# An attention and mixture-of-experts kernel: heads packed to 16 rows, scores on four row tiles, maxima subtracted by bf16 products, new engine orders

## The diff under test

**Heads without padding.** `wk`, `wq`, keys and queries have `DC` = 2 blocks of 128 columns with eight heads of 16 each. `KV` has four products for keys and two for values in one bank, `Q` is one stage of four products and one copy (two in layer 1). A tile of 32 rows then holds two heads; KB is made in two forms, each with the other head's rows at zero (as before by `C_PAIR`). The weights still arrive padded and are packed on the chip: by DVE at the start (`raw0`, a place in `wgu`), for layer 1 by POOL during the expert phase (`pack_weights1`). Layer 1's biases go through a small DRAM tensor (`load_layer1`, issued by SP in layer 0's half (1, 1)).

**Scores.** S runs on four tiles of 32 rows into four banks; one reduce over 16 sets of 120 follows each S instead of two over 8.

**Maxima.** `split` writes the maxima as a bf16 number and a bf16 remainder (two casts, two differences), `MT` transposes them as two bf16 products, ACT copies the result to `mxT` (stage `MTs`), and `ST` adds to each set of four products four bf16 ones of `sel16` (-1 in the two rows of a head) and `mxT`. `lower` is gone, and ST0 waits for `MTs`.

**Mask.** In layer 1, four bf16 products of `row16` and the mask's row stand ahead of each S group, and the exponentials take the mask as their bias from `maskT`, which a transposing DMA of 3840 single numbers loads. `kaug` and its product are gone.

**Orders.** A new role `d` is the batch three before. Of the table:

```diff
-    "Pool0": "rstd1:n xb:n rstd2:b scatter:c",
+    "Pool0": "rstd2:c xb:b rstd1:n scatter:d",
...
-    "Pool1": "rstd1:n xb:n gather:m rstd2:b scatter:c",
+    "Pool1": "rstd1:a xb:a rstd2:c gather:m scatter:d",
```

The diff, cut to its core:

```diff
+        at_role = {"d": (u - 1, 0) if s else (u - 2, 1), "a": (u, s), "b": (u, 0) if s else (u - 1, 1), "c": (u - 1, s),
...
+            def pack_weights1():
+
+                e.wait_ge(w_small1, NSMALL1)
+                e.wait_ge(w_mask, 16)
+                for i, w in enumerate((wk, wq)):
+                    e.tensor_copy(packed(w), padded(raw1[i])).then_inc(pack_s, 1)
+                for h in range(2):
+                    e.tensor_tensor(kbias[h][:], kb[:], cc(C_PAIR + h, 1).broadcast_to([P, DC]), ALU.mult
+                                    ).then_inc(pack_s, 1)
+                e.tensor_scalar(maskT[:], maskT_i[:], 0.0, MASKED * SCALE, ALU.is_gt, ALU.mult).then_inc(pack_s, 1)
...
+                    k = ps[:, 4 * s, 0:DC * LK].rearrange("p (c k) -> p c k", c=DC)
+                    for h in range(2):
+                        pair = cst[:, C_PAIR + h:C_PAIR + h + 1]
+                        if L == 0:
+                            ins = e.activation(KB[s][:, :, h, :], k, ACT.Identity, bias=zero[:, 0:1], scale=pair)
+                        else:
+                            for c in range(DC):
+                                ins = e.activation(KB[s][:, c, h, :], k[:, c, :], ACT.Identity,
+                                                   bias=kbias[h][:, c:c + 1], scale=pair)
                     ins.then_inc(sig["KB", s], 1)
...
+                def maxima_T(u, s):
+
+                    e.wait_ge(sig["MT", s], at("MT", L, u))
+                    e.activation(mxT[s][:], ps[:, 4 * s, 0:LQ], ACT.Copy).then_inc(sig["MTs", s], 1)
...
+                    masked = maskT[:, bass.ds(u * 2 + s, 1)] if L else 0.0
...
-                    row = MAXROW + 2 * r
-                    for g in range(2):
-                        top = mxp[:].rearrange("p (g h m t) -> p g t m h", g=2, h=2, t=QT)[:, g]
-                        ins = e.tensor_reduce(
-                            top[:, :, row:row + 2, :],
-                            ps[:, 4 * s + 2 * g:4 * s + 2 * g + 2, 0:4 * LK].rearrange(
-                                "p t (i h k) -> p t i h k", i=2, h=2), AX.X, ALU.max)
-                    ins.then_inc(sig["mx", s], 1)
-
-                def lower(u, s):
-
-                    e.wait_ge(sig["MT", s], at("MT", L, u))
-                    e.tensor_tensor(Q[s][:], Q[s][:], bc(ps[:, 4 * s, 0:LQ], 1, HT), ALU.add
-                                    ).then_inc(sig["QM", s], 1)
+                    e.tensor_reduce(mx[:, r].rearrange("p j t h -> p j (t h)"),
+                                    ps[:, 4 * s:4 * s + 4, 0:4 * LK].rearrange("p j (x k) -> p j x k", k=LK),
+                                    AX.X, ALU.max).then_inc(sig["mx", s], 1)
+
+                def split(u, s):
+
+                    e.wait_ge(sig["mx", s], at("mx", L, u, 2))
+                    top = mx[:].rearrange("p c j t h -> p t j h c")
+                    hi, lo = (mx16[:, :, :, 4 * i:4 * i + 4].rearrange("p t j (h c) -> p t j h c", c=DC)
+                              for i in range(2))
+                    for t in range(QT):
+                        ins = e.tensor_copy(hi[:, t], top[:, t])
+                    ins.then_inc(sig["hi", s], 1)
+                    e.wait_ge(sig["hi", s], at("hi", L, u))
+                    for t in range(QT):
+                        ins = e.tensor_tensor(lo[:, t], top[:, t], hi[:, t], ALU.subtract)
+                    ins.then_inc(sig["lo", s], 1)
 
                 def outputs(u, s):
...
+                    tiles = [slice(j * HP, (j + 1) * HP) for j in range(G)]
+                    if L == 1:
+                        for j, rows in enumerate(tiles):
+                            e.matmul(ps[:, 4 * s + j, 0:4 * LK].rearrange("p (x k) -> p x k", k=LK),
+                                     row16[rows, :], bc(mrow[s][rows, :], 1, 4), start=True, stop=False)
+                    for t in range(QT):
+                        for j, rows in enumerate(tiles):
+                            mm = e.matmul(ps[:, 4 * s + j, t * 2 * LK:(t + 1) * 2 * LK],
+                                          Q[s][rows, r, t * P:(t + 1) * P],
+                                          KB[s][rows, r].rearrange("p h k -> p (h k)"),
+                                          start=(L == 0), stop=(L == 0 or t == QT - 1))
                     mm.then_inc(sig["S", s], 1)
 
                 def MT(u, s):
-                    e.wait_ge(sig["mx", s], at("mx", L, u, 2))
-                    for t in range(QT):
-                        mm = e.transpose(ps[:, 4 * s, t * P:(t + 1) * P],
-                                         mxp[:].rearrange("p (c t) -> p c t", t=QT)[:, :, t], ident)
+                    e.wait_ge(sig["lo", s], at("lo", L, u))
+                    for t in range(QT):
+                        mm = e.matmul(ps[:, 4 * s, t * P:(t + 1) * P],
+                                      mx16[:, t].rearrange("p j r -> p (j r)"), mat16[:, 0:P],
+                                      start=True, stop=True)
                     mm.then_inc(sig["MT", s], 1)
 
                 def ST(u, s, r):
                     if r == 0:
-                        e.wait_ge(sig["QM", s], at("QM", L, u))
+                        e.wait_ge(sig["MTs", s], at("MTs", L, u))
                     else:
                         e.wait_ge(sig["Pr", s], at("Pr", L, u, 1))
-                    for i in range(2):
-                        for j in range(G):
-                            rows = slice(j * HP, (j + 1) * HP)
-                            mm = e.matmul(ps[0:LK, 4 * s + j, i * LQ:(i + 1) * LQ],
-                                          KB[s][rows, 2 * r + i, j % 2, :], Q[s][rows, 2 * r + i, :],
-                                          start=True, stop=True)
+                    tiles = [slice(j * HP, (j + 1) * HP) for j in range(G)]
+                    for h in range(2):
+                        for j, rows in enumerate(tiles):
+                            e.matmul(ps[0:LK, 4 * s + j, h * LQ:(h + 1) * LQ], KB[s][rows, r, h, :], Q[s][rows, r, :],
+                                     start=True, stop=False)
+                        for j, rows in enumerate(tiles):
+                            mm = e.matmul(ps[0:LK, 4 * s + j, h * LQ:(h + 1) * LQ], sel16[rows, h * DC + r, :],
+                                          mxT[s][rows, :], start=False, stop=True)
                     mm.then_inc(sig["ST", s], 1)
```

More of the change, by code:

```diff
@@ L125, in run_halves @@
     half(NIT, 1)
+    half(NIT + 1, 0)
 def consts():
@@ L639, in keys @@
                 def keys(u, s):
[L641 to L646 removed]
+                    e.wait_ge(sig["KV_ps", s], at("KV_ps", L, u))
@@ L1168, in KV @@
                     e.wait_ge(sig["ld", s], at("ld", L, u))
[L1169 to L1174 removed]
+                    bank_free(u, s)
+                    for i in range(DC):
@@ L1192, in project_q @@
+                def project_q(u, s):
+                    e.wait_ge(sig["xT1", s], at("xT1", L, u))
+                    for i in range(DC):
                         for c in range(DC):
-                            mm = e.matmul(ps[:, 4 * s + 1 - half, i % 2 * LQ:(i % 2 + 1) * LQ],
+                            mm = e.matmul(ps[:, 4 * s + 1, i * LQ:(i + 1) * LQ],
                                           wq[:, c, i * P:(i + 1) * P], xnT[s][:, c, :],
@@ L1326, in attention_phase @@
                     stages[f"ST{r}"] = lambda u, s, r=r: ST(u, s, r)
-                for half in range(2):
-                    stages[f"Q{half}"] = lambda u, s, half=half: project_q(u, s, half)
+                stages["Q"] = project_q
                 if L == 0:
```

234 lines of the change are left out of this document (126 added, 108 removed), and 4 rows, old and new, of the table PER.

## The computation

```python
x = x + L0_xattn(layernorm(x), ctx, ctx, Wq, Wk, Wv, Wo, bo)
x = x + L0_ffn(layernorm(x), ...)          # 4 of 16 experts, shared network, x added inside
x = x + L1_xattn(layernorm(x), ctx, mask, q_w, q_b, k_w, k_b, v_w, v_b)
x = x + L1_ffn(layernorm(x), ...)          # 2 of 16 experts, shared network
...
# L0_xattn: 16 heads of 16
attn = softmax(einsum('bnhc,bmhc->bhnm', q @ Wq.T, k @ Wk.T) * 16 ** -0.5)
out = einsum('bhnm,bmhc->bnhc', attn, v @ Wv.T).reshape(B, QL, 256) @ Wo.T + bo
...
# L1_xattn: biases, a mask over the keys of each batch, no output projection
scores = where(mask > 0, -inf, q k / sqrt(16));  out = softmax(scores) v
```

## Where the time went without the edit

| what | value |
|---|---|
| time, median of 3 runs | 2771.66 us (2771.08 to 2776.46) |
| profiled execution: span | 3211.6 us (no other time is given for it) |
| instructions | 52941 |
| PE busy | 2501.5 us, 78% |
| PEld busy | 1935.5 us, 60% |
| DVE busy | 1619.2 us, 50% |
| ACT busy | 1173.3 us, 37% |
| POOL busy | 998.9 us, 31% |
| granted TensorE clock, mean | 0.885 |
| attention, layer 0 / experts, layer 0 | about 20 to 1060 / 1095 to 1600 us |
| attention, layer 1 / experts, layer 1 | about 1630 to 2730 / 2756 to 3030 us |
| last gather | about 3040 to 3212 us |

### One profiled run, no edit

How to read it: one execution, slowest core, us unless ns; L and a number is a source line. 1 busy time by engine, 2 the same in 40 slices (tenths; PEclk the granted TensorE clock), 3 DMA queues, 4 the chain that set the end, 5 groups by cost and what they waited for, 6 DMA issues and landing times.

```text
span 3211.6 us, 52941 instructions
## 1 busy us (share of the span) xinstructions
PE 2501.5 (78%) x16160; PEld 1935.5 (60%) x16161; DVE 1619.2 (50%) x5230; ACT 1173.3 (37%) x2564; POOL 998.9 (31%) x1104
## 2 busy tenths in 40 slices
PE   6888888888897499999768787788788877699400
PEld 4667676667676387778545565555556655587400
DVE  2655555556565344444336555455455545344333
ACT  3444444445353133333234434334343443233100
POOL 1232333332323500000134434434443442400366
PEclk9998989999898799999889889889898889899755
DMA  4111111111111544444431212211221120544465
GB/s 163 43 64 42 58 47 57 49 63 42 63 43 55 138 151 148 148 150 149 133 108 60 71 64 62 70 61 60 63 70 55 60 76 33 136 149 148 144 178 171
DMA packets 202635, 292.72 MB, mean 91 GB/s; under 512 B 30423, under 2 KB 151514, under 8 KB 202074
## 3 DMA queue, kind: packets, MB, share of 16 engines
q1 hardware_dynamic: 160522, 185.09, 18.0%
q0 software_dynamic: 37456, 102.81, 10.2%
q10 hardware_dynamic: 4608, 4.20, 0.9%
HBM read 155.65 MB, written 136.34 MB: 91 GB/s over the span
## 4 chain that ended last, share of the span: by engine, by line
PE 54%; another core or an unknown queue 12%; DVE 10%; issue 9%; ACT 8%; POOL 4%; DMA 3%; SPq 0%; DVEq 0%; POOLq 0%; ACTq 0%
PE ps L1358 12%; PE ps L1293 7%; PE ps L1366 6%; PE ps L1212 5%; PE ps L1193 4%; PE ps L1233 3%; ACT W L667 3%; POOL ygath L543 3%; PE ps L1371 3%; PE ps L1176 2%; DVE mxp L846 2%; PE ps L1281 2%; PE ps L1268 2%; PE ps L1377 1%
## 5 line engine op out<-in xcount | busy, mean ns | idle before, releaser
L510 POOL DMA_INDIRECT xsort<-xn,xidx x384 | 377.7, 984 | 570.7 <-DVE xidx L1050 467.8
L846 DVE TENSOR_REDUCE mxp<-ps 128x8 f32<-128x960 f32 x256 | 284.6, 1154 | 498.2 <-PE ps L1212 268.3
L1358 PE MATMUL ps<-wgu,ygath 128*128 x1664 | 440.6, 387 | 28.0 <-issue 23.3
L543 POOL DMA_INDIRECT ygath<-ysort,yidx x384 | 371.2, 967 | 152.3 <-issue 107.6
L1212 PE MATMUL ps<-KB,Q 64*128 64x240 f32 x2048 | 287.5, 428 | 100.7 <-DVE mxp L846 80.3
L1100 DVE TENSOR_TENSOR ygath<-ygath,ps 128x128 f32<-128x128 f32 x416 | 119.5, 287 | 441.6 <-ACT ygath L744 441.6
L667 ACT ACTIVATE W<-ps 120x1024 f32<-120x1024 f32 x256 | 249.6, 1034 | 239.8 <-remote 169.8
L1358 PEld LDWEIGHTS ps<-wgu,ygath 128*128 128x128 f32 x1664 | 284.9, 191 | 74.2 <-issue 52.2
L1212 PEld LDWEIGHTS ps<-KB,Q 64*128 64x128 f32 x2048 | 218.3, 218 | 165.7 <-DVE mxp L846 86.9
L1293 PE MATMUL ps<-W,wsgu 128*128 128x256 f32 x1024 | 290.7, 434 | 1.2 <-ACT th L691 1.2
L1193 PE MATMUL ps<-xnT,wq 128*128 128x256 f32 x1024 | 280.0, 422 | 10.8 <-ACT xnT L630 9.3
(11 more groups left out here) (160 smaller groups left out, 4027.9 us busy)
## 6 DMA issues: line engine op xcount, KB each, us to landing
ygath<-xsort SPq DMA_DIRECT2D x416, 128.0 KB, 2.0
ysort<-ygath SPq DMA_DIRECT2D x208, 256.0 KB, 2.3
based<-XO SPq DMA_DIRECT2D x64, 256.0 KB
XB<-in_x SPq DMA_DIRECT2D x32, 256.0 KB
wgu<-in_wgu SPq DMA_DIRECT2D x2, 4096.0 KB, 14.3
XB<-based SPq DMA_DIRECT2D x32, 256.0 KB
X<-based SPq DMA_DIRECT2D x32, 256.0 KB
out_x<-X SPq DMA_DIRECT2D x32, 256.0 KB
```

The lines of the kernel that those rows point to most:

```text
L510: e.indirect_dma_start(out=xsort, in_=xn2[s][:, t, :], in_offset=None, out_offset=bass.IndirectOffsetOnAxis(ap=xidx[s][:, t * 4 + k:t * 4 ...
L543: e.indirect_dma_start(out=ygath[s][:, t * 4 + k, :], out_offset=None, in_=ysort, in_offset=bass.IndirectOffsetOnAxis(ap=yidx[s][:, t * 4 ...
L846: ins = e.tensor_reduce(top[:, :, row:row + 2, :], ps[:, 4 * s + 2 * g:4 * s + 2 * g + 2, 0:4 * LK].rearrange("p t (i h k) -> p t i h k", ...
L1358: mm = e.matmul(ps[:, 2 + h, 0:2 * F], xtT[h][:, c, :], wgu[:, bass.ds(x * (DC * 2 * F) + c * 2 * F, 2 * F)], start=(c == 0), stop=(c == D ...
```

## Expected

TensorE was taken to bound both layers. Over 31 halves each, 3.7 us saved in layer 0 and 2.0 in layer 1 give 177; with 2 once only, 179 off 2771.7: forecast 2590, own range 2545 to 2635, full range 2500 to 2695.

## Measured

Faster: a run takes 7.6% less time than it did.

The changed kernel takes 2562.78 us (median of four runs, 2561.38 to 2567.03) against 2773.54 for the kernel before on the same chip: a ratio of 0.924, 95% interval 0.923 to 0.925, a gain of 210.8 us. The forecast was 2590, a gain of 179, with 2545 to 2635 as its own range.

A forecast was written before the change was run, and what follows sets the result against it.

The forecast's parts named there:

- The bound before, layer 0: Layer 0 of the kernel before: TensorE sets the half, 24.9 us of work in some 25.2.
- The bound before, layer 1: Layer 1 of the kernel before: TensorE has 23.6 us of work in a half of some 24.8.
- The terms on TensorE: TensorE's work per half: -3.75 us in layer 0, to 21.1; -4.15 in layer 1, to 19.5.
- Layer 1's new bound: Layer 1 after: a round through POOL and DVE, rstd1 to scatter, stops the half at 22.8 us, a gain of 2.0.
- The orders: New stage orders on the engines: 0.4 us of waits added in layer 0, giving 21.5 against 25.2 a half.
- Once only: Fill, drain, start-up weight copies and the mask's load, outside the steady halves: -2 us in sum.
- The evacuation decides: Maxima's reduces hardly shrink, so layer 0 loses the 1.5 us gain on scores: 2637 us; chance 0.14.
- POOL is not the bound of layer 1: Layer 1 goes to TensorE's 19.5 us with 1.2 of waits, 20.7 a half: 2525 us; chance 0.17.
- The clock: TensorE, waiting more, stays at 1.2 GHz longer and the kernel gets slower, 2886 us in one case; chance 0.07.
- No change: The half is set by a round through the engines that neither loses nor gains: 2770 us; chance 0.03.

The follow-up runs named there:

- old orders in layer 1: Changed kernel with layer 1's four engine orders as before the change, MTs ahead of KB on ACT: 2718.5 us.
- new orders, old arithmetic: Kernel before, with its padded heads, keys and queries, put in the changed kernel's engine orders: 2889.1 us.
- the run without xb: Changed kernel with layer 1's xb on POOL cut from 512 columns to one of each row: 2539.8 us.
- the run with x1 ahead: Changed kernel with x1 ahead of choose, base and weigh in layer 1's DVE order: 2546.6 us, ratio 0.918 to before.
- gather ahead of rstd2: Changed kernel with the gather moved ahead of rstd2 in layer 1's POOL order: 2787.1 us.

## Afterwards

### Why the prediction was right

**The bound before, layer 0.** Right: 24.92 of TensorE's work was forecast as 24.9. The half was put at 25.2, by the average that the median left; it is 25.78, the work and the wait of 0.86 that stood in the earlier trace rows and was not added.

**The bound before, layer 1.** Right that it was TensorE, but its work was put too low: 23.6 forecast, 24.7 measured (97% of 25.49). The half is therefore 25.49 and not 24.8, and two of the expectations above (old orders in layer 1; new orders, old arithmetic) start from too little work for the same reason.

**The terms on TensorE.** Forecast and measured, per half: keys -0.9 and -0.78; queries -1.85 and -1.92; scores -1.5 and -1.61; maxima's transposes -0.1 and +0.06; subtraction +0.6 and +0.44. Layer 1's mask rows, +0.6, are 0.21 for each of two groups, +0.42. No row of before gave a price for the bf16 rows. They cost 0.22 of an upper bound of 2.1 for each ST group; the 0.3 was a guess between wide bounds, and that it came so close is luck. With smaller shifts the work fell by 3.8 where 3.75 was forecast. The waits were mis-sized: they fall by 0.4 where +0.1 was forecast.

**Layer 1's new bound.** Right in place and size: 22.8 forecast, 23.1 measured, by the same links. The link nmr to variance was 4.7 and is 5.2, the cast's 0.8 being in it; the run without xb and the run with x1 ahead both cut the round where the forecast put it. Since the half before was 25.49, this term is 31 x 2.4 = 74 (74.8 by the table) instead of 62.

**The orders.** Right for the pair, wrong in the reading: they were priced as +0.4 of waits beside a gain of the arithmetic that would stand by itself. The runs show that it does not: new orders with the old arithmetic lose 1.5 and 2.4 us a half, the new arithmetic with the old orders gains 1.2 in layer 0 (with MTs placed well; 0.8 is lost with MTs behind xn1) and loses 2.5 in layer 1, where only one place of MTs was tried. With the old orders the granted clock was below 1.00 (0.98 and 0.96 in layer 0, 0.89 in layer 1), so a part of what they lose is the clock's. That the sum came out is because the terms were read along TensorE's and POOL's new order, where the two parts fit.

**Once only.** This term failed most: -2 forecast, -16 measured. It is 14 of the 37 us by which the gain between the two profiles exceeds the 179; the halves of layer 0 give 10 and those of layer 1 give 13. The start and the middle gave 8 us each. Part of it lies in the first half of each phase, where the engines wait for each other and the granted clock was 0.76 and 0.70 (13 to 48 and 1430 to 1465 us of before); the rest was not taken apart. The query projection of the first half, before and after:

```profile
22.11 6.77 PE L1193 MATMUL ps<-xnT,wq 128*128 128x256 f32 x16 [0.69 <-ACT xnT L630]
```

```profile
24.37 2.51 PE L1266 MATMUL ps<-xnT,wq 128*128 128x256 f32 x8
```

6.8 us became 2.5 there, where a steady half saves 1.9. The mask's transposing load, put at +5, was issued at 61.8 us and landed 5.2 us later; it lengthens none of layer 0's first halves (one of 20.24, then three of 21.51 to 21.52).

**The rivals.** *The evacuation decides*: no; in layer 0 S1 waits for no maximum after the change. In layer 1 it waits 0.6 us for max0, beside POOL's round. But DVE was closer than the forecast's 19.5 under 21.1: the run without the subtraction shows a round of 21.7 through DVE, of which the reduce of the maxima is 2.17. The Trainium skill, in "TensorEngine Tiling (Array Packing)", section PSUM Bottleneck, warns that copying out of PSUM may become the bottleneck; the trace agrees in part, since choose to place, 9.7 us of that round, works on the routing and not on the scores. *POOL is not the bound of layer 1*: refuted by the round without slack and by the two runs that cut it. *The clock*: granted in full in the steady stretches of the changed kernel, but the mechanism is real: gather ahead of rstd2 had 0.83 and took 0.4% longer than before (ratio 1.004, interval 1.003 to 1.006), and layer 1 in its old orders had 0.89. *No change*: refuted by the ratio of 0.924.

**What stays open.** In the run with layer 0's old orders, layer 1 has the changed kernel's code, and yet its half was 22.47. There the cast mostly began 0.2 to 0.3 us ahead of xb and took 0.17 us; only in four halves in a row did it begin 0.3 behind xb and take 0.97. Three of those halves took 23.1 to 23.2 us and the fourth 25.6. This shows the cast's price once more, with xb whole. What decides which of the two rhythms the kernel takes was not tried.

### What to carry to other kernels

Orders written out by hand fit one set of durations: price arithmetic and order along the same walk, since either one alone can lose. When a stage is moved on an engine, ask who waits for what then stands behind it: moving the gather by one place cost 8 us a half, because the second rstd behind it feeds the first stage of TensorE's half. An instruction with slack of its own can still lengthen a round: POOL waits 2.6 us behind xb, yet xb held up the cast, which is a link of the round. Cutting xb to one column showed this.
